# Pairs of chunks in one PSUM bank, other places for a tile's steps, and a changed first stage of a graph kernel

### What does this kernel compute?

```python
h = layernorm(x)                                  # 12500 x 256, float32
hW = einsum('nd,rde->rne', h, weight)             # 8 edge types
msg = hW[edge_type, src]                          # 212500 edges, sorted by dst
m = segment_sum(msg, dst); deg = maximum(segment_sum(1, dst), 1)
x = x + h @ sl_w.T + sl_b + m / deg
z = layernorm(x)
fx, xm = z @ W_fx + b_fx, z @ W_x + b_x           # 8 heads of 64
sw = softmax((xm @ W_slice + b_slice) / temp)     # slice weights of each node
token = einsum('nc,ng->gc', fx, sw) / (sw.sum(nodes) + 1e-5)
out = x + (attention(token W_q, token W_k, token W_v) spread back by sw) @ W_out + b_out
```

### What does the change do?

In the periods, two chunks share a PSUM bank (192 columns each), so that three banks hold six chunks in place of three; TensorE counts `summed` once for each pair (9 in a tile), waits for a free bank once for each pair, and VectorE and GpSimd wait for the pair. Eleven step numbers move. The gathers of the first tile are issued before GpSimd reads the flag and branches. In `prepare`, the fourth edge list (dst shifted by one) is gone, the edge lists have two buffers and are fetched two turns ahead, x has four buffers in place of three, the small statistics have two, a turn stores its table part first, the last row of each weight is loaded once in place of 128 times and spread by TensorE, and ScalarE and VectorE do other things in another order, with part of the clearing of `acc` ahead of the turns.

```diff
-    XR = 3
+    XR = 4
-    raw = sb(scope, "p_raw", [MC, 4, 2, P], I32)
+    raw = sb(scope, "p_raw", [MC, 2, 3, 2, P], I32)
-    w_last = sb(scope, "p_w_last", [P, R, D])
+    w_last = sb(scope, "p_w_last", [1, R, D])
...
             def load_edges(e):
-                if e:
-                    sp.wait_ge(rows_ok, e)
-                for n, (a, shift) in enumerate(((dst, 0), (typ, 0), (src, 0), (dst, 1))):
-                    sp.dma_start(raw[:, n, :, :], edges(a, e, shift)).then_inc(raw_in, 16)
+                if e >= 2:
+                    sp.wait_ge(rows_ok, e - 1)
+                for n, a in enumerate((dst, typ, src)):
+                    sp.dma_start(raw[:, e % 2, n, :, :], edges(a, e)).then_inc(raw_in[e % 2], 16)
...
             for i in range(TURNS):
-                if i + 1 < EDGE_TURNS:
-                    load_edges(i + 1)
+                store_table(i)
                 if i + XR < TURNS:
                     load_x(i + XR)
-                store_table(i)
+                if i + 2 < EDGE_TURNS:
+                    load_edges(i + 2)
...
-                if i == 6:
-                    sp.dma_start(w_last[:, :, :], w_rel[:, D - 1:D, :].rearrange("r a n -> a r n").to_broadcast((P, R, D))).then_inc(rel_in, 16)
...
+            def last_rows(n):
+                dve.wait_ge(last_ps, n + 1)
+                if n == 0:
+                    dve.wait_ge(rel_in, 16 * DH)
+                    dve.wait_ge(ones_col, 2)
+                for h in range(DH):
+                    w = w_sb[:, h, n * R // 2:(n + 1) * R // 2, 0:D]
+                    nc.vector.tensor_tensor(w, w, p_fold[:, :, :].rearrange("p a (b d) -> p (a b) d", d=D), ALU.subtract).then_inc(rel_ok, 1)
...
-    S_HT, S_HTC, S_OWN, S_OWNADD = 10 - CPT, 11 - CPT, 13 - CPT, 14 - CPT
-    S_DEG, S_XS, S_STATS, S_AGGR, S_STD, S_XN = 14, 15, 16, 17, 18, 22
-    S_XT, S_XTC, S_LG, S_ADD, S_MIN, S_EXP = 23, 24, 26, 28, 29, 30
-    S_INV, S_REAL, S_SW, S_SUM, S_TOK, S_SWT, S_SWTC, S_OUT = 35, 36, 37, 39, 43, 47, 48, 50
+    S_HT, S_HTC, S_OWN, S_OWNADD = 10 - CPT, 11 - CPT, 15 - CPT, 16 - CPT
+    S_DEG, S_XS, S_STATS, S_AGGR, S_STD, S_XN = 14, 15, 16, 17, 18, 20
+    S_XT, S_XTC, S_LG, S_ADD, S_MIN, S_EXP = 24, 25, 26, 28, 29, 30
+    S_INV, S_REAL, S_SW, S_SUM, S_TOK, S_SWT, S_SWTC, S_OUT = 35, 36, 37, 39, 47, 49, 50, 50
...
+            for c in range(CPT):
+                pool.indirect_dma_start(
+                    out=rows[:, c, :], out_offset=None, in_=table,
+                    in_offset=bass.IndirectOffsetOnAxis(ap=idx[:, 0, c:c + 1], axis=0),
+                ).then_inc(gathered[c], 16)
             general = pool.value_load(flag[0:1, 0:1], min_val=0, max_val=1)
             with pool.If(general == 0):
...
-                            if not (first and k == 0):
-
-                                pool.wait_ge(summed, (p - 1) * CPT + c + 1)
-                                pool.sem_inc(passed, 1)
+                            if first and k == 0:
+                                continue
+
+                            pool.wait_ge(summed, (p - 1) * PAIRS + c // 2 + 1)
+                            pool.sem_inc(passed, 1)
...
-                    dve.wait_ge(summed, q + 1)
+                    if c % 2 == 0:
+                        dve.wait_ge(summed, p * PAIRS + c // 2 + 1)
...
-                    back = BANKS if c >= BANKS else min(b for b in range(1, CPT) if (c - b) % CPT % BANKS == c % BANKS)
-                    if not (first and k == 0 and c < BANKS):
-                        pe.wait_ge(added, q - back + 1)
+                    pair, half = divmod(c, 2)
+                    if half == 0 and not (first and k == 0 and pair < BANKS):
+
+                        pe.wait_ge(added, p * CPT + 2 * (pair - BANKS + 1) if pair >= BANKS
+                                   else (p - 1) * CPT + min(2 * (pair - BANKS + 1 + PAIRS), CPT))
                     for h in range(DH):
-                        e = nc.tensor.matmul(p_chunk[:, c % BANKS, h * KEYS:(h + 1) * KEYS], rows[:, c, h * P:(h + 1) * P],
+                        at = half * KW + h * KEYS
+                        e = nc.tensor.matmul(p_chunk[:, pair % BANKS, at:at + KEYS], rows[:, c, h * P:(h + 1) * P],
                                              spot[:, c, :], start=True, stop=True)
-                    e.then_inc(summed, 1)
+                    if half or c == CPT - 1:
+                        e.then_inc(summed, 1)
```

More of the change, by code:

```diff
@@ L42 @@
 BANKS = 3
+PAIRS = -(-CPT // 2)
+assert PAIRS % BANKS == 0 and 2 * KW <= 512
 BACK = 2
@@ L151, in prepare @@
     stats = sb(scope, "p_stats", [P, TPT, 6])
[L152 to L156, removed]
+    mv = sb(scope, "p_mv", [P, 2, TPT, 2])
+    var = sb(scope, "p_var", [P, 2, TPT])
+    std = sb(scope, "p_std", [P, 2, TPT])
+    rstd = sb(scope, "p_rstd", [P, 2, TPT])
+    shift = sb(scope, "p_shift", [P, 2, TPT])
     slw = sb(scope, "p_slw", [P, DH, D])
     pick = sb(scope, "p_pick", [P, P])
-    raw = sb(scope, "p_raw", [MC, 4, 2, P], I32)
-    rows = sb(scope, "p_rows", [MC, 2, 4, 2, P])
+    raw = sb(scope, "p_raw", [MC, 2, 3, 2, P], I32)
+    rows = sb(scope, "p_rows", [MC, 2, 3, 2, P])
     key = sb(scope, "p_key", [MC, 2, 2, P])
     place = sb(scope, "p_place", [MC, 2, P])
-    junk = sb(scope, "p_junk", [MC, 2, P])
+    junk = sb(scope, "p_junk", [MC, 2, P - 1])
     ends = sb(scope, "p_ends", [MC, 3, TURNS])
@@ L202, in prepare @@
     table_out = [sem(f"table_out{b}") for b in range(2)]
-    raw_in = sem("raw_in")
+    raw_in = [sem(f"raw_in{b}") for b in range(2)]
     rows_ok = sem("rows_ok")
@@ L218, in prepare @@
     w_in = sem("w_in")
+    last_in = sem("last_in")
+    last_ps = sem("last_ps")
     tmp_ok = sem("tmp_ok")
@@ L225, in prepare @@
     EDGE_TURNS = TURNS // 2
-    FOLD_AT = EDGE_TURNS + 1
+    FOLD_AT = EDGE_TURNS
+    CLEARED = 6
     SMALL = DH + H + 3
@@ L230, in nodes, with edges @@
         return a[i * RING:(i + 1) * RING, :].rearrange("(p k) d -> p k d", k=TPT)
-    def edges(a, e, shift=0):
+    def edges(a, e):
         n = 2 * MC * P
-        return a[e * n + shift:(e + 1) * n + shift].rearrange("(e c p) -> c e p", e=2, p=P)
+        return a[e * n:(e + 1) * n].rearrange("(e c p) -> c e p", e=2, p=P)
     with nc.Block() as block:
@@ L258, in _ @@
             load_x(1)
+            load_edges(1)
             for h in range(DH):
@@ L261, in _ @@
             load_x(2)
+            load_x(3)
             for i in range(TURNS):
-                if i + 1 < EDGE_TURNS:
-                    load_edges(i + 1)
+                store_table(i)
                 if i + XR < TURNS:
                     load_x(i + XR)
-                store_table(i)
+                if i + 2 < EDGE_TURNS:
+                    load_edges(i + 2)
                 if i == 1:
@@ L271, in _ @@
                 if i == 2:
+                    sp.dma_start(w_last[:, :, :], w_rel[:, D - 1:D, :].rearrange("r a n -> a r n")).then_inc(last_in, 16)
                     for h in range(DH):
@@ L279, in _ @@
                     sp.dma_start(tmp[:, :], temp.rearrange("a h b c -> (a b c) h").to_broadcast((P, H))).then_inc(w_in, 16)
-                if i in (4, 5):
-                    h = i - 4
+                if i in (5, 6):
+                    h = i - 5
                     sp.dma_start(w_sb[:, h, :, 0:D], w_rel[:, h * P:(h + 1) * P, :].rearrange("r p n -> p r n")).then_inc(rel_in, 16)
-                if i == 6:
-                    sp.dma_start(w_last[:, :, :], w_rel[:, D - 1:D, :].rearrange("r a n -> a r n").to_broadcast((P, R, D))).then_inc(rel_in, 16)
-                if i == FOLD_AT:
+                if i == EDGE_TURNS + 1:
                     sp.wait_ge(at_ok, 1)
                     sp.dma_start(starts.rearrange("(i c) -> c i", c=MC), at_i[:, :], allow_slow_non_contiguous=True).then_inc(starts_out, 16)
-                if i == FOLD_AT + 1:
+                if i == EDGE_TURNS + 2:
                     sp.wait_ge(starts_out, 16)
@@ L344, in edge_turn @@
                 nc.vector.tensor_tensor(place[:, :, :], rows[:, b, 0, :, :], start.to_broadcast((MC, 2, P)), ALU.subtract).then_inc(loc_ok, 1)
-                nc.vector.tensor_tensor(junk[:, :, :], rows[:, b, 0, :, :], rows[:, b, 3, :, :], ALU.subtract).then_inc(order_ok, 1)
+                nc.vector.tensor_tensor(junk[:, :, :], rows[:, b, 0, :, 0:P - 1], rows[:, b, 0, :, 1:P], ALU.subtract).then_inc(order_ok, 1)
                 nc.vector.tensor_copy(ends[:, 1, 2 * e:2 * e + 2], rows[:, b, 0, :, 0])
@@ L394, in fold, with clear @@
                     nc.vector.tensor_tensor(heads(wxs[:, h, :]), heads(p_small[:, :]), per_head(rtmp[:, :]), ALU.mult).then_inc(wx_ok, 1)
+            def clear(a):
+                nc.vector.memset(acc[:, a, 0:RING], 0.0).then_inc(acc_ok, 1)
+            def last_rows(n):
[6 more added lines that the diff above has]
+                    nc.vector.tensor_tensor(w, w, p_fold[:, :, :].rearrange("p a (b d) -> p (a b) d", d=D), ALU.subtract).then_inc(rel_ok, 1)
```

(76 more changed lines are left out.)

### Where does the old version spend its time?

The page is one execution under the profiler, slowest core; times in us unless marked ns, Lnnn a source line. Parts: engine busy times, 40 slices in busy tenths (PEclk is TensorE's granted clock), DMA queues, the critical chain, the costliest instruction groups (busy, mean ns, idle before and its releaser), DMA issues. The chain is left out here.

```text
span 2523.4 us, 50477 instructions
## 1 busy us (share of the span) xinstructions
PE 2283.7 (90%) x13306; PEld 1973.6 (78%) x13306; DVE 1335.0 (53%) x3689; ACT 696.4 (28%) x2400; POOL 1684.3 (67%) x1797
## 2 busy tenths in 40 slices
PE   1369999999999999999999999999999999998999
PEld 0258888888878888888788878888888888886888
DVE  5635555555555555555555556555555555552222
ACT  5602222223323323233233323333233233221000
POOL 0067777777777777777777777777777777750550
PEclk9999999999999999999999999999999999998899
DMA  8843444444444444444444444444444444443792
GB/s 255 256 120 114 126 133 136 134 135 137 136 136 135 131 132 136 138 136 137 135 137 135 136 138 136 137 137 135 126 135 137 137 137 136 136 107 131 279 375 76
DMA packets 169181, 372.18 MB, mean 147 GB/s; under 512 B 38098, under 2 KB 86363, under 8 KB 168861
## 3 DMA queue, kind: packets, MB, share of 16 engines
q0 software_dynamic: 79968, 218.47, 30.4%
q1 hardware_dynamic: 74781, 137.09, 16.0%
q10 hardware_dynamic: 14112, 12.85, 1.5%
HBM read 304.04 MB, written 64.23 MB: 146 GB/s over the span
## 5 line engine op out<-in xcount | busy, mean ns | idle before, releaser
L1114 POOL DMA_INDIRECT a_rows<-table,a_idx x1666 | 1609.1, 966 | 511.3 <-issue 366.3
L1287 PE MATMUL ap_chunk<-a_spot,a_rows 128*128 128x96 f32 x6664 | 928.4, 278 | 136.4 <-DVE acc L1210 66.6
L1287 PEld LDWEIGHTS ap_chunk<-a_spot,a_rows 128*128 128x128 f32 x6664 | 879.0, 195 | 210.4 <-DVE acc L1210 82.4
L1210 DVE TENSOR_TENSOR acc<-acc,ap_chunk 128x192 f32 x1666 | 586.5, 352 | 769.6 <-PE ap_chunk L1287 703.2
L1302 PE MATMUL ap_acc<-w_sb,acc 128*128 128x257 f32 x3136 | 777.0, 391 | 0.4 <-DVE s_sx L714 0.4
L1302 PEld LDWEIGHTS ap_acc<-w_sb,acc 128*128 128x128 f32 x3136 | 579.1, 195 | 71.0 <-issue 0.6
L786 ACT ACTIVATE s_ex<-s_lg,s_least 128x64 f32<-128x64 f32 x776 | 258.8, 335 | 155.7 <-DVE s_least L740 155.7
L777 ACT ACTIVATE s_hT<-sp_x 128x256 f32<-128x256 f32 x98 | 37.6, 384 | 712.9 <-PE sp_x L818 712.9
L1190 DVE TENSOR_TENSOR a_spot<-a_count,keys 128x384 f32<-128x384 f32 (+1 forms) x392 | 225.8, 577 | 1.1 <-issue 1.1
L849 PEld LDWEIGHTS sp_tok<-s_xn,s_sw 128*128 128x128 f32 x784 | 149.6, 191 | 64.3 <-issue 45.4
L849 PE MATMUL sp_tok<-s_xn,s_sw 128*128 128x256 f32 x784 | 187.0, 382 | 2.9 <-DVE s_sw L755 2.9
(11 more groups left out here) (167 smaller groups left out, 1272.0 us busy)
## 6 DMA issues: line engine op xcount, KB each, us to landing
mid<-s_sx SPq DMA_DIRECT2D x98, 384.0 KB, 2.9
o_sl<-mid SPq DMA_DIRECT2D x98, 384.0 KB, 14.2
a_rows<-table,a_idx POOLq DMA_INDIRECT x1666
p_x<-in_x SPq DMA_DIRECT2D x14, 896.0 KB
table<-p_hn SPq DMA_DIRECT2D x14, 896.0 KB, 8.5
s_bs<-in_x SPq DMA_DIRECT2D x98, 128.0 KB, 3.0
s_hrow<-table SPq DMA_DIRECT2D x98, 128.0 KB, 3.9
out<-o_ot ACTq DMA_DIRECT2D x98, 128.0 KB, 5.4
```

The lines of the kernel that those rows point to most:

```text
L1114: pool.indirect_dma_start(out=rows[:, c, :], out_offset=None, in_=table, in_offset=bass.IndirectOffsetOnAxis(ap=idx[:, k, c:c + 1], axis=0 ...
L1210: nc.vector.tensor_tensor(a, a, p_chunk[:, c % BANKS, 0:KW].rearrange("p (a l) -> p a l", l=LOC), ALU.add).then_inc(added, 1)
L1287: e = nc.tensor.matmul(p_chunk[:, c % BANKS, h * KEYS:(h + 1) * KEYS], rows[:, c, h * P:(h + 1) * P], spot[:, c, :], start=True, stop=True)
```

### How long did it take before?

| what | value |
|---|---|
| median of 3 runs | 2517.38 us (2515.28 to 2518.66) |
| profiled execution, its own time | 2525.44 us |
| its span | 2523.4 us |
| granted TensorE clock, mean | 0.982 |
| TensorE busy | 2283.7 us, 90% |
| VectorE busy | 1335.0 us, 53% |
| ScalarE busy | 696.4 us, 28% |
| GpSimd busy | 1684.3 us, 67% |
| the 1666 gathers on GpSimd (line 1114) | 1609.1 us busy, 966 ns each, 511.3 us idle just before them |
| the sums of the chunks on TensorE (line 1287) | 928.4 us busy, 136.4 us idle before them |

### What was predicted before the run?

GpSimd's gathers were taken to bound the periods (0 us gained), transfers nearly the first stage. Gains of 7.5 + 4 + 1 = 12.5 us, less 1 us, took 2517.4 to about 2506 us, 8 in 10 between 2494 and 2517.

### Faster or slower?

The kernel needs nearly the same time, 0.26% more.

The changed kernel took 2524.01 us (median of 20 runs, 2515.54 to 2534.92), beside 2518.4 us for the kernel before in the same count of runs (2511.1 to 2527.93). The ratio is 1.0026, 95% interval 1.0015 to 1.0037: slower by about 6 us, where 2506 us had been forecast.

The account below looks back on a forecast made before the run.

Parts of the forecast that it names:

- The change leaves the number of gathers and their 1.27 us; the periods give 0 us: Periods: 1666 gathers at about 1.27 us make the 2,115 us from 137 to 2250; the change gains 0 us there.
- GpSimd waits for nobody: Periods: the gap before a gather is never longer than 0.3 us, so GpSimd sets the pace, not TensorE.
- TensorE's waits for VectorE only stand in for waits for rows: Periods: TensorE would otherwise spend these waits waiting for rows; six chunks in PSUM and other step places shorten only them.
- The slack of TensorE: Periods: TensorE, busy 380.40 of 400 us, follows GpSimd with 1.1 us of slack in each period of 21.5 us.
- the strongest way to be slower: Periods: TensorE stops 1.6 us more per period, 0.5 us beyond slack, 98 times: 2555 us; slower by over 0.2%: 0.10.
- 7.5 us for 1.9 MB less to move: First stage: one edge list (0.85 MB) and the 128-fold last rows (1.05 MB) go, at 255 GB/s.
- 4 us for deeper buffers: First stage: deeper buffers fill part of the holes between transfers, some 4 us gained.
- The wait of 5.6 us for the last rows: First stage: dropping the 128-fold last rows also ends the 5.62 us wait for them.
- The 1 us counted for new waits of VectorE: Subtracted from the 12.5 us gain: 1 us lost to new waits of VectorE.
- Gathers ahead of the branch: Start of periods: gathers begin about 4.11 us earlier, but flag and branch then delay tile 1; 1 us counted.

### Why was the prediction wrong?

**The measured outcome and its cause.** The change is slower by 5.6 us (2518.4 to 2524.0 us, ratio 1.0026, interval 1.0015 to 1.0037). GpSimd issues 1666 gathers one behind the other and sets the pace. The first one now starts 8.2 us earlier, but the row of them, from the first start to the last end, takes 2130.0 us in place of 2116.3. The 13.7 us are longer gathers, not gaps: GpSimd's busy time went from 1684.3 to 1698.0 us with the same 1797 instructions. A gather that starts while VectorE is in an operation that reads two SBUF tensors (the one-hot compare, the product of exponentials and reciprocals, the running sum) is held until that operation has ended and lasts up to 1.48 us in place of 0.95; one that starts beside an operation with one of its two inputs in PSUM is not. Such starts cost 32.4 us before and 47.0 us after. With these three operations replaced by ones with a single SBUF input, in both kernels, the rows of gathers took 2092.8 us (change) and 2093.9 us (before), and the changed kernel was the faster one, 2487.7 against 2497.1 us. The replacements that lasted as long as the originals held none of the 139 gathers that started well inside them; the two that were shorter still held theirs. The Trainium skill states in "SBUF — State Buffer", section "Who interferes with whom", that a VectorE instruction with two SBUF inputs contends with a GpSimd instruction that reads SBUF. The gathers take their row numbers from SBUF, and by that rule the traces agree: of the gathers that started well inside such an operation, 157 of 157 were lengthened after the change and 138 of 138 before.

**"The change leaves the number of gathers and their 1.27 us; the periods give 0 us": this is the step that failed.** Their number stayed, their duration did not. It was right that GpSimd waits for nobody, before and after, and that TensorE's waits for VectorE only stand in for waits for rows. But the duration of a gather was taken as a constant, although its mean in the trace of before, 966 ns, already stood above the 0.95 us of most single gathers. This remainder, 34 us in all, depends on how VectorE's work falls against the starts of the gathers, and the change moves just that.

**Which part of it does this.** The new places of a tile's steps, put alone into the kernel of before, raised the excess from 34.3 to 59.2 us and the time to 2545.7 us (ratio 1.0091). They more than halve TensorE's waits for VectorE (from 400 to 1800 us, 30.8 in place of 66.8 us); TensorE then waits for rows to land (55.5 us in place of 4.5). In the three profiles where it does that, the excess is 47.8 to 59.2 us, in the three where it waits for VectorE instead, 31.4 to 34.3. That VectorE's work is tied to the rhythm of the gathers by this, and meets their starts more often, is the reading that fits; the traces show the starts (of 1666, those in such operations are 285 with the new places alone, 243 with the changed periods alone, 224 after, 190 before), and no run here changed the phase alone, so this link is argued and not shown. The pairs alone do not raise the excess: with pairs and the old places the excess was 31.4 us, but TensorE waited 79.4 us for the normalised tile and fell so far behind that the gathers had 40.6 us of gaps (2553.0 us).

**The slack of TensorE was judged too kindly, though it decided nothing in the whole change.** The forecast gave it 1.1 us in each period and named its falling behind as the strongest way to be slower, at 2555 us. It wasn't what happened: no gap before a gather is above 0.3 us after. With parts of the change it did happen, with pairs, first stage and the old places at 2553 us, and also with the changed first stage alone at 2531.9 us (ratio 1.0055), where the addition of a chunk lagged 14.3 us behind its gather in place of 7.6. What in a first stage makes TensorE lag in unchanged periods is not settled.

**First stage: right in direction, mis-sized.** 7.5 us for 1.9 MB less to move and 4 us for deeper buffers were counted; the stage ended 4.5 us earlier (GpSimd goes on behind its last barrier at 127.97 us in place of 132.45). That is one pair of profiles: in three others with the old first stage this point lies at 133.1 to 135.0 us, in three others with the changed one at 126.7 to 127.0, and by the four of each the stage is 6.6 us shorter. The bytes went as counted (372.18 to 370.24 MB in all), but they did not give their time: with the change the second half of the stage isn't bound by transfers, its DMA share fell from 0.86 to 0.65. The wait of 5.6 us for the last rows is gone, but VectorE stood 7.00 us for the weights of the edge types to land, ahead of the next turn's statistics, and 4.99 us for a product of TensorE's just ahead of those of the last turn; from 60 to 125 us it was idle for 28.6 us in place of 24.0. How much of each wait reached the end of the stage isn't shown. The 1 us counted for new waits of VectorE reached nothing: no gap before a gather grew.

**Gathers ahead of the branch: more than counted.** 1 us was given, because reading the flag and branching were expected to come back between tile 0 and tile 1. They did not: the gathers on either side of the branch are 1.25 us apart like all others, and the first one starts 0.37 us after what precedes it in place of 4.11. In the trace the register is read from 136.67 us on, while the gathers ahead of it run until 150.4. That is 3.7 us, all kept.

In sum: -4.5 (first stage) -3.7 (branch) +13.7 (gathers) = +5.5 us, where -11.5 us had been forecast. These terms come from one profile of each kernel, and the length of the same first stage varies by 1.3 to 2.6 us from profile to profile; that they meet the 5.6 us between the medians so closely is in part luck.

### What carries over to other kernels?

When one engine issues a long row of like instructions back to back, compare its mean with its median: here 966 against 946 ns, some 33 us in all, was interference from another engine, and any reordering of that engine's work can raise or lower it. Before moving steps around gathers issued by GpSimd, look at which VectorE operations read two SBUF tensors; fewer such operations would be worth more here (an estimate: 21 and 36 us, what the two kernels gained when the three were replaced) than the waits of TensorE that the move took away. An operation with one SBUF input in its place is worth it only if it holds no gather itself, so count the long gathers again. Test the parts of a combined change alone as well: here the new step places alone were slower by 0.9%, the first stage alone and the periods alone by 0.55% each, and the whole by 0.26%.

### What did the runs show of the hardware that was not expected?

- A gather issued by GpSimd that starts inside a VectorE operation with two SBUF inputs is held until that operation's end: it ends 0.81 to 0.83 us after it and is longer by up to 0.53 us (1.48 against 0.95), while 467 of them that started beside the addition of a PSUM tensor to an SBUF tensor had 0.2 us of excess in all. Starts in an operation's last 0.1 us cost nothing.
- With one SBUF input it depends on the form: a compare of 128x480 that took 646 ns held none of 73 gathers, one of 128x384 that took 370 to 389 ns (551 to 553 with two inputs) held all 75, and a multiplication by 1.0 over 128x512 in 435 to 448 ns all 50.
- A read of a register from SBUF and a branch behind 17 gathers cost GpSimd no time that the trace shows (1.25 us between the gathers on either side), while ahead of the first gather GpSimd stood idle for 4.11 us.
- The kernel with the changed first stage alone ran at a mean granted clock of 0.972 to 0.979 in seven executions, with TensorE's program in the periods unchanged, against 0.984 to 0.990 in 14 executions of before.
